# Two graph layers and a gated pass: the node terms of each block as one product of 192 columns

### Which function is being tuned?

```python
def _L0_gnn_ref(x, W0, b0, W1, b1, W2, b2, edge_src, edge_dst):
    for i in range(2):
        h_self = x @ W1[i] + b1[i]
        h_nb = x @ W0[i] + b0[i]
        agg = segment_sum(h_nb[edge_src], edge_dst, num_segments=n)
        x = concatenate([h_self, agg], axis=-1) @ W2[i] + b2[i]
        x = x / std(x, axis=-1, ddof=1, keepdims=True)
    return x

h = maximum(_layernorm(x), 0.0)
x = x + _L0_gnn_ref(h, ...)
h = maximum(_layernorm(x), 0.0)
x = x + _L1_gnn_ref(h, ...)      # the gated pass over the edges
```

### What does the change do?

`wa` and `wb` become one tensor `wab` with the columns of `wb` first. Each block is multiplied once, with 192 columns, in place of twice with 96. A batch is four blocks in place of five; its results lie in two banks of PSUM, and four such slots take turns in place of three banks for the terms and two for the own rows. ScalarE copies the own rows right behind the high part, ahead of the middle part of the batch before, and one signal (`own_kept`) stands for both copies. Arithmetic, stores and their order stay as they were, but for the size of the batch.

```diff
-                left = tmp("left", [P, 2, 5, D])
-                own_rows = tmp("own", [P, 2, 5, D])
-                p_g = own.enter_context(nc.psum_tensor(tag + "g", [P, 3, 512], F32))
-                p_s = own.enter_context(nc.psum_tensor(tag + "s", [P, 2, 512], F32))
+                left = tmp("left", [P, 2, TERMS, D])
+                own_rows = tmp("own", [P, 2, TERMS, D])
+                p_t = own.enter_context(nc.psum_tensor(tag + "t", [P, TSLOTS, TERMS // 2, 512], F32))
...
                 def _(pe):
                     for b in range(batches):
-                        if b >= 3:
-                            pe.wait_ge(left_done, b - 2)
+                        if b >= TSLOTS:
+                            pe.wait_ge(left_done, b - TSLOTS + 1)
+                            pe.wait_ge(own_kept, b - TSLOTS + 1)
                         for rows, first, last in pieces(b):
                             for i in range(first, last):
-                                at = (5 * b + i) * P
-                                m = pe.matmul(p_g[0:rows, b % 3, i * D:(i + 1) * D],
-                                              feat[:, at:at + rows], wb[:, layer, :], start=True, stop=True)
+                                at = (TERMS * b + i) * P
+                                m = pe.matmul(p_t[0:rows, b % TSLOTS, i // 2, i % 2 * 2 * D:(i % 2 + 1) * 2 * D],
+                                              feat[:, at:at + rows], wab[:, layer, :], start=True, stop=True)
                         m.then_inc(made, 1)
-                        if b >= 2:
-                            pe.wait_ge(own_kept, b - 1)
-                        for rows, first, last in pieces(b):
-                            for i in range(first, last):
-                                at = (5 * b + i) * P
-                                m = pe.matmul(p_s[0:rows, b % 2, i * D:(i + 1) * D],
-                                              feat[:, at:at + rows], wa[:, layer, :], start=True, stop=True)
-                        m.then_inc(own_made, 1)
...
                             act.wait_ge(made, b + 1)
                             for rows, first, last in pieces(b):
-                                i = act.activation(terms(rows, b, first, last, 0),
-                                                   fresh(rows, b, first, last), ACT.Copy)
-                            i.then_inc(high_done, 1)
+                                act.activation(terms(rows, b, first, last, 0),
+                                               fresh(rows, b, first, last, 0), ACT.Copy)
+                            if b >= 2:
+                                act.wait_ge(own_out[b % 2], 16 * (b // 2))
+                            for rows, first, last in pieces(b):
+                                i = act.activation(spread(own_rows[0:rows, b % 2, first:last, :]),
+                                                   fresh(rows, b, first, last, 1), ACT.Copy)
+                            i.then_inc(own_kept, 1)
                         if b >= 1:
                             act.wait_ge(left_done, b)
...
                         if b < batches:
-                            dve.wait_ge(high_done, b + 1)
+                            dve.wait_ge(own_kept, b + 1)
```

More of the change, by code:

```diff
@@ L50 @@
 assert NBODY * 6 + 2 == ND and sum(ZRUN) == ZP
+TERMS, TSLOTS = 4, 4
 QUAD = 4
@@ L129, in gnn @@
         window = sb("window", [P, WIN])
-        wa = sb("wa", [D1, 2, D])
-        wb = sb("wb", [D1, 2, D])
+        wab = sb("wab", [D1, 2, 2 * D])
         w_pre = sb("w_pre", [D1, 2 * D])
@@ L400, in _ @@
                     act.wait_ge(w_mul, 1)
-                    for n, to in enumerate((wa[:, 0, :], wa[:, 1, :], wb[:, 0, :], wb[:, 1, :], wu_sum[:, :])):
+                    for n, to in enumerate((wab[:, 0, D:2 * D], wab[:, 1, D:2 * D], wab[:, 0, 0:D],
+                                            wab[:, 1, 0:D], wu_sum[:, :])):
                         act.activation(to, p_w[:, n, 0:D], ACT.Copy).then_inc(w_out, 1)
@@ L741, in tmp @@
                     return own.enter_context(nc.sbuf_tensor(tag + name, shape, dt))
-                left = tmp("left", [P, 2, 5, D])
-                own_rows = tmp("own", [P, 2, 5, D])
-                p_g = own.enter_context(nc.psum_tensor(tag + "g", [P, 3, 512], F32))
-                p_s = own.enter_context(nc.psum_tensor(tag + "s", [P, 2, 512], F32))
-                (cleared, made, high_done, left_done, mid_done, low_done, own_made, own_kept, rows_out) = names(
-                    *(tag + n for n in ("cleared", "made", "high_done", "left_done", "mid_done",
-                                        "low_done", "own_made", "own_kept", "rows_out")))
+                left = tmp("left", [P, 2, TERMS, D])
@@ L750, in node_terms @@
+                own_rows = tmp("own", [P, 2, TERMS, D])
+                p_t = own.enter_context(nc.psum_tensor(tag + "t", [P, TSLOTS, TERMS // 2, 512], F32))
+                (cleared, made, left_done, mid_done, low_done, own_kept, rows_out) = names(
+                    *(tag + n for n in ("cleared", "made", "left_done", "mid_done",
+                                        "low_done", "own_kept", "rows_out")))
                 own_out = [names(tag + f"own_out{k}")[0] for k in range(2)]
-                batches = -(-SB // 5)
+                batches = -(-SB // TERMS)
@@ L752, in node_terms @@
                 block = own.enter_context(nc.Block())
                 def pieces(b):
-                    n = min(5, SB - 5 * b)
-                    whole = n if 5 * b + n < SB else n - 1
-                    return ([(P, 0, whole)] if whole else []) + ([(LAST, whole, n)] if whole < n else [])
+                    n = min(TERMS, SB - TERMS * b)
+                    if n == TERMS:
+                        return [(P, 0, n)]
+                    return [(P if TERMS * b + i < SB - 1 else LAST, i, i + 1) for i in range(n)]
@@ new lines, in spread, with terms, fresh @@
+                def spread(t):
+                    return t.rearrange("p (k i) f -> p k i f", i=2) if t.shape[1] == TERMS else t
+                def terms(rows, b, first, last, part):
+                    return spread(g3[0:rows, TERMS * b + first:TERMS * b + last, part * D:(part + 1) * D])
+                def fresh(rows, b, first, last, part):
+                    slot = p_t[0:rows, b % TSLOTS, :, 0:4 * D].rearrange("p k (i f) -> p k i f", i=2)
+                    cols = slice(part * D, (part + 1) * D)
+                    return slot[:, :, :, cols] if last - first == TERMS else slot[:, first // 2, first % 2:first % 2 + 1, cols]
@@ L800, in _ @@
                                 i = act.activation(terms(rows, b - 1, first, last, 1),
-                                                   left[0:rows, (b - 1) % 2, first:last, :], ACT.Copy)
+                                                   spread(left[0:rows, (b - 1) % 2, first:last, :]), ACT.Copy)
                             i.then_inc(mid_done, 1)
[L803 to L811, removed]
                 @block.vector
@@ L821, in _ @@
                             for rows, first, last in pieces(b):
-                                i = dve.tensor_tensor(left[0:rows, b % 2, first:last, :],
-                                                      fresh(rows, b, first, last),
+                                i = dve.tensor_tensor(spread(left[0:rows, b % 2, first:last, :]),
+                                                      fresh(rows, b, first, last, 0),
                                                       terms(rows, b, first, last, 0), ALU.subtract)
@@ L829, in _ @@
                                 i = dve.tensor_tensor(terms(rows, b - 1, first, last, 2),
-                                                      left[0:rows, (b - 1) % 2, first:last, :],
+                                                      spread(left[0:rows, (b - 1) % 2, first:last, :]),
                                                       terms(rows, b - 1, first, last, 1), ALU.subtract)
@@ L839, in terms_out @@
                         for rows, first, last in pieces(b):
-                            at = (5 * b + first) * P
+                            at = (TERMS * b + first) * P
                             sp.dma_start(g_rows[at:at + (last - first - 1) * P + rows, :]
                                          .rearrange("(i p) q -> p i q", p=rows),
-                                         g3[0:rows, 5 * b + first:5 * b + last, :]).then_inc(rows_out, 16)
+                                         g3[0:rows, TERMS * b + first:TERMS * b + last, :]).then_inc(rows_out, 16)
                         return 16 * len(pieces(b))
```

### Where does the old version spend its time?

How to read it: one execution, slowest core, us unless ns; L and a number is a source line. 1 busy time by engine, 2 the same in 40 slices (tenths; PEclk the granted TensorE clock), 3 DMA queues, 4 the chain that set the end, 5 groups by cost and what they waited for, 6 DMA issues and landing times.

```text
span 7219.5 us, 140400 instructions
## 1 busy us (share of the span) xinstructions
PE 6379.0 (88%) x37124; PEld 5527.4 (77%) x37125; DVE 3798.9 (53%) x14355; ACT 2504.0 (35%) x4837; POOL 4908.8 (68%) x4962
## 2 busy tenths in 40 slices
PE   1099999999988998987999999999999999999998
PEld 1088888888876766666888888888888888888887
DVE  7557787777622222224555555555555555555554
ACT  3056666666511111112233333333233323333333
POOL 1237777777447766656777777777777777777776
PEclk8569999999879999995555555555555555555555
DMA  4256565656578887873333333333333333333332
GB/s 152 87 161 216 212 217 212 216 209 216 181 244 277 284 278 267 272 242 90 94 95 94 94 94 94 94 94 94 94 94 94 94 95 94 94 94 94 94 94 79
DMA packets 497100, 1082.33 MB, mean 150 GB/s; under 512 B 263914, under 2 KB 356211, under 8 KB 457891
## 3 DMA queue, kind: packets, MB, share of 16 engines
q1 hardware_dynamic: 212030, 593.86, 23.3%
q0 software_dynamic: 211632, 454.72, 23.0%
q10 hardware_dynamic: 73074, 29.50, 1.5%
HBM read 778.73 MB, written 302.12 MB: 150 GB/s over the span
## 4 chain that ended last, share of the span: by engine, by line
POOL 41%; issue 13%; POOLq 0%; DMA 0%; PE 0%; DVE 0%; DVEq 0%; ACT 0%; SPq 0%; ACTq 0%
POOL g_got L1908 41%; POOLq L1904 0%; POOLq L180 0%; DMA g_idx<-idx_dram 0%; PE g_seg L2011 0%; DMA g_got<-rows_p,g_idx 0%; DMA g_x_row<-x_mid 0%; DMA out<-g_row 0%; DVEq L1917 0%; ACT L2035 0%; POOLq L1880 0%; DVE g_sums L1920 0%; SPq L429 0%; DVE g_row L2094 0%; PE g_node L1983 0%
## 5 line engine op out<-in xcount | busy, mean ns | idle before, releaser
L1908 POOL DMA_INDIRECT g_got<-rows_p,g_idx x3125 | 2958.0, 947 | 1021.8 <-issue 1021.8
L2001 PE MATMUL g_edge<-w_edge,g_attr 32*128 32x192 f32 (+2 forms) x7500 | 2360.1, 500 | 30.8 <-DMA g_attr<-in_edge_t 30.8
L2001 PEld LDWEIGHTS g_edge<-w_edge,g_attr 32*128 32x128 f32 x7500 | 2044.8, 327 | 98.2 <-issue 74.6
L2011 PEld LDWEIGHTS g_seg<-g_hot,g_msg 128*97 128x97 f32 x6250 | 1067.1, 280 | 571.4 <-DVE g_sums L1920 347.0
L2101 DVE TENSOR_TENSOR g_got<-g_got,g_edge 128x960 f32<-128x960 f32 x625 | 721.5, 1154 | 1440.9 <-DMA g_got<-rows_p,g_idx 1434.7
L2011 PE MATMUL g_seg<-g_hot,g_msg 128*97 128x32 f32 x6250 | 1143.0, 350 | 265.1 <-DVE g_sums L1920 254.6
L2046 ACT ACTIVATE g_got<-g_got 128x480 f32<-128x480 f32 x625 | 376.6, 603 | 2723.0 <-DVE g_got L2101 2723.0
L916 POOL DMA_INDIRECT a_z_got<-g_rows,a_z_src x816 | 969.8, 1189 | 304.7 <-issue 223.2
L882 ACT ACTIVATE blk<-a_build 128x784 bf16<-128x784 f32 x1184 | 966.5, 823 | 469.5 <-PE a_build L877 466.7
L1267 PE MATMUL a_y<-g,blk 128*128 128x288 bf16 x7252 | 1073.9, 287 | 0.2 <-ACT blk L882 0.2
L1715 PE MATMUL b_y<-g,blk 128*128 128x288 bf16 x7252 | 1007.4, 290 | 15.0 <-DMA blk<-blocks_a 15.0
(11 more groups left out here) (273 smaller groups left out, 4671.1 us busy)
## 6 DMA issues: line engine op xcount, KB each, us to landing
blocks_a<-blk SPq DMA_DIRECT2D x148, 1568.0 KB
blk<-blocks_a SPq DMA_DIRECT2D x148, 1568.0 KB
g_got<-rows_p,g_idx POOLq DMA_INDIRECT x3125
g_attr<-in_edge_t SPq DMA_DIRECT2D x625, 80.0 KB
g_rows<-g SPq DMA_DIRECT2D x38, 360.0 KB
a_z_got<-g_rows,a_z_src POOLq DMA_INDIRECT x816
b_z_got<-g_rows,b_z_src POOLq DMA_INDIRECT x816
y_rows<-t_own SPq DMA_DIRECT2D x38, 240.0 KB
```

Of the source, the lines that this page charges most:

```text
L1908: pool.indirect_dma_start(got[:, k, t * pitch:t * pitch + width], None, table, bass.IndirectOffsetOnAxis(idx[:, at:at + 1], axis=0))\
L2001: i = pe.matmul(p_edge[:, RING3[k], a:b], edge[:, k, t * P:(t + 1) * P], w_edge[:, a - first:b - first], start=True, stop=True)
L2011: i = pe.matmul(p_seg[:, 0:WIN], msg[:, k, t, :], hot[:, k, t, :], start=t == 0, stop=t == TPC - 1)
```

### How fast was the old version?

| | before |
|---|---|
| time, median of 3 runs | 7221.03 us (7220.78 to 7225.81) |
| profiled execution, its own time | 7221.46 us |
| span of the profiled execution | 7219.5 us |
| mean granted TensorE clock | 0.689 |
| TensorE products busy | 6379.0 us (88%) |
| TensorE weight loads busy | 5527.4 us (77%) |
| VectorE busy | 3798.9 us (53%) |
| ScalarE busy | 2504.0 us (35%) |
| GpSimd busy | 4908.8 us (68%) |
| node-term products of both layers, first start to last start | 359.5 to 441.8 us and 1951.9 to 2035.2 us |

### What did the forecast say?

TensorE at 1.2 GHz was taken to bound both node-term stages; blocks falling from 0.853 to 0.64 to 0.68 us save 17 to 21 us a stage, 34 to 42 in two, from 7221.03 us: 7183 us, range 7173 to 7197.

### What happened to the run time?

Run time stayed within half a per cent, up by 0.35%.

| | before | after |
|---|---|---|
| median | 7221.03 us (7214.03 to 7225.81, 7 runs) | 7245.33 us (7239.36 to 7255.88, 7 runs) |
| ratio | | 1.0035, 95% interval 1.0023 to 1.0047 |
| span of the profiled execution | 7219.5 us | 7239.6 us |

What follows compares the result with a forecast made beforehand.

Steps and rivals of the forecast that it cites:

- the sum: Two node-term stages: each falls from 83.6 us to 62.7 to 66.6 us, saving 34 to 42 us in two.
- The strongest way to slower: Node-term stages: own-row store takes 7.5 us, a batch 3.75 us, a stage 92 us, kernel 7238 us; slower 0.02.
- The saving in the stages: Two node-term stages: loading each block's nodes once for 192 columns saves 17 to 21 us per stage.
- A block was to cost: Node-term stages: a block on TensorE falls from 0.853 us to 0.64 to 0.68 us.
- The price of a pass: TensorE, node-term stages: a 192-column pass takes 0.32 us at two cycles a column, 0.34 us by the edge products.
- Little loss: Node-term stages, own rows' two buffers: each store must land within about two batches, expected to cost little; no size given.

### Why was the prediction wrong: right in the stage, blind to the code behind it?

The forecast was 7183 us, faster with a chance of 0.93; the kernel took 7245.33 us against 7221.03, slower by a ratio of 1.0035 (1.0023 to 1.0047).

**The main cause of the slower time is the place of TensorE's code in the first layer.** One product per block in place of two takes 371 instructions out of TensorE's program ahead of that layer. Its loop, unchanged itself, thereby starts at another place in the program, and after each of its 11 jumps back TensorE now waits twice where it waited once: behind the first jump 3.2 us, then four products, then 5.4 us more. Over the layer that is 11 waits more, 60.5 us of TensorE's time, and the layer took 1550.9 us in place of 1473.4. The other 17 us are not taken apart: VectorE, ScalarE and the gathers also stand still in those waits, and in the 3 us behind one TensorE's granted clock is 0.54, close to the 1.2 GHz level. With 24 empty TensorE instructions put ahead of the layer the changed kernel took 7165.3 us, its first layer 1472.3 us; with 115 there and 115 ahead of the second layer, 7163.87 us and 1470.1 us. The kernel before with 141 empty instructions at the two places, its work untouched, took 7316.74 us, its first layer 1547.4 us. So the place of the loop alone makes or takes the loss.

What TensorE waits for is a fetch of instructions. The profile names no engine that releases TensorE from the second wait, but in all 11 of these waits of the changed kernel one transfer of 16 KB of instructions starts and lands, 1.2 to 1.6 us before TensorE goes on. Over the first layer 144 such transfers ran in the two kernels that have the loss (the changed kernel, and the kernel before with 141 empty instructions), and 133 or 134 in the three that have not (the kernel before, and the changed kernel with 24 or with 115 and 115). Behind a jump the second transfer starts 6.5 to 7.7 us after the first in all five. Where the loop starts in a good place TensorE has code enough to run meanwhile; in the bad place it has four products.

The Trainium skill, page "Runtime: NRT & Kernel Launch", section "Instruction fetch mechanics", states that instructions come in blocks of 256, fetched one ahead in order, and that a taken jump to a block that is no longer there has to wait for it. These runs agree: 115 more or 24 more removed the second wait, and 141 more on the other kernel brought it in behind the same four products. By that page 371 fewer and 141 more differ by two whole blocks, the same place in a block.

The second wait took 5.2 to 6.6 us in the changed kernel and 5.4 to 5.8 us in the kernel before with 141 empty instructions. Two stores of 1568 KB each, issued at the jump, take up the transfers meanwhile: the DMA share is 0.97 from 591 to 597 us in the changed kernel. They do so in the kernel before too (0.99 from 608 to 615 us), so they do not make the difference between the two. Whether the wait would be shorter with these stores elsewhere was not tried.

**The step that failed** is the sum's silent premise that nothing outside of the two node-term stages moves. Every term of the sum was about the stages; what the shorter program does to the loops behind it was put at nothing, and it cost 77.5 us in the first layer. The 40.3 us of the stages alone would have given 7181 us, inside the stated range of 7173 to 7197 us. The strongest way to slower that was named was another one: a store of the own rows that takes 7.5 us from the copy to the free buffer, two batches long. Two batches took 4.80 us.

**The saving in the stages was right in size.** 17 to 21 us each were forecast, 34 to 42 in all; 21.3 and 19.0 us were measured. The way there was partly another. A block was to cost 0.64 to 0.68 us, held by TensorE at 1.2 GHz. The price of a pass was right: where the granted clock was 0.50, passes started 0.32 us apart (around 408 us). But a block cost 0.60 us (4.80 us for eight blocks), held by the store of the own rows: ScalarE waited 26.6 us in the first stage for a buffer whose store had not landed.

```profile
ACT t_own L794 <- DMA y_rows<-t_own: 26.6, 22, 2.6
```

Little loss had been reckoned there; it is what sets the pace of the stage now. It cost nothing against the forecast because TensorE's clock did not stay at the 1.2 GHz level: it was granted 0.67 to 0.85 on average over the three stretches of 20 us of the first stage, against 0.50 in all of it before, and where it was granted 1.00, the 2.4 GHz level, passes started 0.16 us apart (370 to 373 us). Two things that were not forecast, a faster TensorE and the wait for the store, offset each other; that the sum of the stages came out in the forecast range is partly luck.

**A gain that was not forecast: 19.9 us in the second layer**, 1175.4 us against 1195.3. It too goes with a place of code, but with VectorE's, whose program grew by 15 instructions in each of the two stages. With 30 empty instructions on VectorE ahead of the second layer, the kernel before had 1184.5 us there, and with ScalarE's and SyncE's code moved as well 1180.0 us, one run each. Empty instructions on TensorE alone, 26 or 141 ahead of that layer, did not bring the gain (1205.0 and 1199.4 us). The traces show part of the way: at the start of a body VectorE waits, 11 times in the layer. In the three kernels with its code of before (the kernel before, also with 26 or 141 empty instructions on TensorE) two transfers of instructions of 8 KB land in each of these waits, which last 6.8 to 7.1 us on average. In the five others (the changed kernel, also with 24 or 115 and 115 on TensorE, and the kernel before with 30 on VectorE, alone or with the other two engines) one lands, and they last 5.8 to 6.1 us. From the kernel before to the changed one that is 11 us of the 19.9; the rest of the gain is not taken apart.

Together: 40.3 us saved in the stages, 77.5 lost and 19.9 gained by places of code, 2.8 more in the rest: 20.1 us, the difference of the two spans. With the first layer's loss taken away by empty instructions, the change is worth a ratio of 0.992 (0.9903 to 0.9936), some 54 us, of which about 18 belong to the second layer and not to the products.

### What carries over to other kernels?

A change that adds or removes instructions ahead of a long loop also moves that loop, on every engine whose program it touches. So after such a change compare the untouched stages first, and look at the first instructions after the jump back: two waits for nothing shown, with a handful of instructions between them, say that the loop starts in a bad place, and the profile's count of instruction transfers over that stage, one more per jump (144 against 134 here for 11 jumps, give or take one), shows that it is a fetch. A few empty instructions where that engine is idle anyway settle the question, and may be the cure; a comparison of two versions is fair only with the loops in equally good places.

### What was not expected of the hardware?

- A jump back of TensorE in the loop of the first layer cost 3.0 to 3.7 us in the five kernels whose first layer was taken apart; where the loop starts in the bad place, 5.2 to 6.6 us more. The 11 jumps made that 74 to 77.5 us, 1% of the kernel.
- After a jump the first transfer of 16 KB of instructions started 0.1 to 0.8 us after TensorE's stop, and the next one only 6.5 to 7.7 us after the first, whether TensorE waited for it or not.
- With products of 96 columns of f32, TensorE stayed at a granted clock of 0.50 through 80 us (360 to 440 us) in which it was busy without a gap; with products of 192 columns, and busy for less of the time, it was granted 0.67 to 0.85. Before:

```profile
360.00:440.00 80.00, 80.00 (x376) 80.00 (x376) 22.09 (x37) 29.95 (x55) 0.00 (x0) 0.50 0.48 135
```

After, three stretches of the same stage:

```profile
361.50:381.50 20.00, 17.85 (x85) 16.69 (x86) 6.87 (x14) 9.05 (x21) 0.00 (x0) 0.85 0.45 126
381.50:401.50 20.00, 15.92 (x62) 13.94 (x61) 8.18 (x16) 10.25 (x24) 0.00 (x0) 0.75 0.70 196
401.50:421.50 20.00, 13.83 (x53) 11.74 (x51) 8.18 (x16) 10.25 (x24) 0.00 (x0) 0.67 0.73 204
```

The clock fell stretch by stretch as TensorE's busy time did. What decides it was not tried.
